# All eight second-layer chunks of the last stage in three rounded passes

### What does this kernel compute?

```python
x = x + 0.5 * ffn(layernorm(x))
x = x + linear_attention(layernorm(x))      # 16 heads, 64 features, chunks of 128
x = x + 0.5 * ffn(layernorm(x))

def ffn(x):                                 # 8 experts: 1 clean, 7 alike with perturbed weights
    h = normalise(x) * gamma + beta
    probs = softmax(h @ Wr + br)
    y[e] = gelu(x @ W1[e] + b1[e]) @ W2[e] + b2[e]      # 128 -> 512 -> 128
    return sum(probs[e] * y[e])
```

### What was edited?

Chunks 0 and 4 join the others: ScalarE casts them, VectorE makes their low parts, and TensorE takes the three-pass branch of `ffn_output`. GpSimd keeps chunks 1 and 7. Nothing else is moved.

```diff
-        HIGH_ACT, HIGH_DVE, LOW_POOL, LOW_DVE = (1, 2, 3, 5, 6, 7), (), (1, 7), (2, 3, 5, 6)
+        HIGH_ACT, HIGH_DVE, LOW_POOL, LOW_DVE = tuple(range(K2)), (), (1, 7), (0, 2, 3, 4, 5, 6)
@@ VectorE, ffn_body
                 dve.wait_ge(rstd2_ready, t + 1)
                 if not last:
                     stats(n + 1, following)
+                hid_low(u, 0)
 
                 dve.wait_ge(z_psum, t + 1)
                 step = Steps(dve, z_step, 3 * u)
@@
                 if not first:
                     add_expert(t - 1, 1, u - 1)
                 hid_low(u, 3)
-                if 4 in HIGH_DVE:
-                    hid_high(u, 4)
-                    hid_low(u, 4)
+                hid_low(u, 4)
                 if first:
                     attn_finished(NT - 2, NT - 2)
```

### What did one profiled run look like?

How to read it: one execution, slowest core, us unless ns; L and a number is a source line. 1 busy time by engine, 2 the same in 40 slices (tenths; PEclk the granted TensorE clock), 3 DMA queues, 4 the chain that set the end, 5 groups by cost and what they waited for, 6 DMA issues and landing times.

```text
span 902.1 us, 25153 instructions
## 1 busy us (share of the span) xinstructions
PE 875.8 (97%) x8466; PEld 625.5 (69%) x8466; DVE 692.1 (77%) x1906; ACT 572.5 (63%) x1075; POOL 385.0 (43%) x506
## 2 busy tenths in 40 slices
PE   5999999999999999999999999999999999999997
PEld 3555555566666777777877777777876777777775
DVE  7999988855476678878777778788759777777775
ACT  3665566654555666665666656666546777787775
POOL 5776764400001123221221122222117888888884
PEclk9999999999999999999999999999999999999999
DMA  9000000000003444444333334434400000000000
GB/s 239 13 1 0 12 0 0 1 0 0 0 5 89 119 107 107 118 116 116 99 98 98 98 98 114 116 97 114 118 27 22 24 23 12 23 23 12 23 23 25
DMA packets 46793, 52.60 MB, mean 58 GB/s; under 512 B 8032, under 2 KB 25952, under 8 KB 46752
## 3 DMA queue, kind: packets, MB, share of 16 engines
q1 hardware_dynamic: 45456, 52.06, 22.1%
q10 hardware_dynamic: 1296, 0.01, 0.1%
HBM read 5.58 MB, written 4.19 MB: 11 GB/s over the span
## 4 chain that ended last, share of the span: by engine, by line
PE 83%; ACT 5%; POOL 4%; DVE 4%; issue 2%; DMA 1%; SPq 0%; POOLq 0%; ACTq 0%; DVEq 0%
PE bank L1630 13%; PE bank L1663 6%; PE bank L1478 6%; PE bank L1641 6%; PE bank L1383 5%; PE bank L1385 5%; PE bank L1384 5%; PE bank L1611 4%; PE bank L1430 4%; PE bank L1546 3%; PE bank L1666 3%; PE bank L1378 3%; PE bank L1542 2%; PE bank L1544 2%; PE bank L1543 2%; PE bank L1603 2%
## 5 line engine op out<-in xcount | busy, mean ns | idle before, releaser
L1193 DVE TENSOR_TENSOR aw<-bank,causal 128x512 f32<-128x512 f32 x256 | 159.1, 682 | 47.9 <-PE bank L1630 46.7
L1630 PE MATMUL bank<-qf,kf 64*128 64x128 f32 x2048 | 136.4, 280 | 2.8 <-DVE kf L1243 2.6
L1630 PEld LDWEIGHTS bank<-qf,kf 64*128 64x128 f32 x2048 | 124.2, 189 | 20.6 <-issue 8.2
L591 ACT COPY aw<-bank 128x512 f32<-128x512 f32 x128 | 68.8, 590 | 81.3 <-PE bank L1641 81.2
L765 POOL TENSOR_TENSOR anTl<-xnT,anTh 128x512 fp32r<-128x512 f32 x14 | 18.0, 1287 | 200.2 <-ACT anTh L613 200.2
L574 ACT ACTIVATE qf<-bank 128x512 f32<-128x512 f32 x128 | 69.4, 595 | 51.9 <-PE bank L1611 51.8
L746 POOL TENSOR_TENSOR ez<-two,z 128x32 f32<-128x32 f32 x16 | 93.8, 5866 | 8.0 <-DVE z L1156 8.0
L1663 PE MATMUL bank<-aw,v_aug 128*32 128x256 f32 x1024 | 80.2, 385 | 0.0
L1430 PE MATMUL bank<-qf,w_clean 128*128 128x512 f32 x128 | 68.8, 622 | 0.0
L1641 PE MATMUL bank<-qf,kf 64*128 64x128 f32 x1024 | 68.1, 272 | 0.0
L717 POOL TENSOR_TENSOR var_eps<-mean_var,eps_tile 128x4 f32<-128x4 f32 x48 | 10.4, 217 | 134.6 <-DVE mean_var L941 134.5
(11 more groups left out here) (241 smaller groups left out, 2184.5 us busy)
## 6 DMA issues: line engine op xcount, KB each, us to landing
qk_stack<-qk_high SPq DMA_DIRECT2D x128, 128.0 KB, 2.7
qk_stack<-qk_low SPq DMA_DIRECT2D x128, 128.0 KB, 2.7
den<-ctxT SPq DMA_DIRECT2D x32, 128.0 KB, 2.0
ctxv<-ctxT SPq DMA_DIRECT2D x32, 128.0 KB, 2.0
out_x<-x_all SPq DMA_DIRECT2D x16, 256.0 KB, 2.3
x_all<-in_L_attn_x SPq DMA_DIRECT2D x7, 512.0 KB, 7.2
x_all<-in_L_attn_x SPq DMA_DIRECT2D x2, 256.0 KB, 4.8
w_clean<-in_L_ffn_W SPq DMA_DIRECT2D x2, 256.0 KB, 4.4
```

Of the source, the lines that this page charges most:

```text
L591: nc.scalar.copy(aw[g % 2][:, :, e, :, P:S], CROSS_BANK[e][:, :].rearrange("p (b y t) -> p b y t", b=NSEQ, y=2)).then_inc(cross_ready, 1)
L1193: V.tensor_tensor(blocks, DIAG_BANK[b][e][:, :].rearrange("p (y k t) -> p y k t", y=2, k=2), causal[:, :].unsqueeze(1).unsqueeze(1).to_bro ...
L1630: last = mm(DIAG_BANK[b][e][:, at:at + P], k[rows, cols], q[rows, cols], start=True, stop=True)
```

### What were the times without the change?

| what | before |
|---|---|
| time, median of three | 903.3 us (903.04 to 905.7) |
| the profiled execution, its span | 903.79 us, 902.1 us |
| busy share of the span: TensorE, VectorE, ScalarE, GpSimd | 97%, 77%, 63%, 43% |
| chain that ended last, TensorE's share | 83% |
| last stage: cast to a high part (L479), mean | 618 ns |
| last stage: subtraction by VectorE (L1139), by GpSimd (L736), mean | 693 ns, 1291 ns |
| 760 to 880 us: TensorE's transpose (L1391) waits for ScalarE (L475) | 4.6 us, 9 times |
| granted TensorE clock, mean | 0.997 of full speed |

### What did the forecast say?

TensorE was taken to set the last stage's pace, with hardly a gap between weight loads. Two exchanges in each of 16 tiles at 0.18 us gave 5.8 us less: 897.4 us forecast, range 895.8 to 900.4 us.

### Did it help?

New time over old: 0.996, so close to no change.

| what | before | after |
|---|---|---|
| time, median of 20 runs each, on the same chip | 903.99 us | 900.47 us |
| ratio to before, 95% interval | 1 | 0.996 [0.995, 0.997] |
| span of the profiled execution | 902.1 us | 899.1 us |

The kernel became faster, by 3.5 us. The prediction had 5.8 us. By the ratio the 903.3 us of the times before become 899.7 us, near the upper end of the predicted range. Lines of the file moved down by one in number: L1384 and L1383 of after are L1385 and L1384 of before, L1541 to L1543 are the three passes by W2, and L1566 is the transpose of the logits, of which each tile has one. Its start serves here as the mark of a tile. VectorE's scaling of the logits moved the other way, from L1153 to L1154.

What follows compares the result with a forecast made beforehand.

Steps and rivals of the forecast that it cites:

- The exchange: TensorE, last stage: replacing one plain float32 product by three rounded passes takes 0.18 us from its stream, 1.33 to 1.15 us.
- The slack of the other engines in a steady tile: Casts (0.62 us each) fit ScalarE's gelu waits of 0.71 and 1.04 us; subtractions (0.69 us) VectorE's 1.25 and 0.86 us.
- The rival: Chunk 4's cast delays ScalarE; TensorE stands 0.62 us at the clean transpose, 907.5 us; chance of slower by over 0.3%: 0.03.
- The step that failed: Last stage: 2 x 16 x 0.18 = 5.8 us, all on the path; little off for the first tile, where VectorE finishes attention.

### Why was the prediction right about the exchange and wrong about the size?

- **The exchange.** A plain product of chunk 0 or 4 against three rounded passes was put at 0.18 us on TensorE's path. It is that: from the third tile of the stage on, a tile takes 13.36 us where it took 13.71 us, 0.35 us for two exchanges, and with either chunk changed alone it takes 13.52 or 13.54 us. From the third tile's transpose of the logits to the last tile's, thirteen tiles on, it is 884.48 - 706.29 = 178.19 us before and 881.69 - 708.04 = 173.65 us after, 4.54 us less.
- **The slack of the other engines in a steady tile.** It was forecast that the two casts and two subtractions fit into waits of ScalarE and VectorE. They do: VectorE's wait at the logits shrank from 1.25 to 0.52 us, and ScalarE's ahead of the sixth gelu from 1.04 to 0.23 us, with no new wait of TensorE.
- **The rival.** It was feared that the added cast of chunk 4 would hold up ScalarE, and with it TensorE at the transpose of the clean output. That did not come about: the wait there is 4.6 us in nine tiles before and after.
- **The step that failed: all 16 tiles were priced by one tile in the middle of the stage, with nothing taken off for the first.** The prediction named VectorE's other work in that tile and said that little was taken off for it. But 903.3 us less the 5.8 us of 32 exchanges is 897.5 us, and the forecast was 897.4 us: it was not priced at all. In the first tile VectorE also sums the attention's last outputs and takes a reciprocal of a whole tile. It was busy for 15.71 of 16.07 us there, against 10.61 of 13.71 us in a steady tile. The two subtractions stand ahead of the sum that TensorE's transposes wait for, and make them start 1.08 us later; with chunk 4 alone in three passes they start 0.63 us later, with chunk 0 alone 0.49 us. So the first tile takes 16.94 us, not 16.07 us less two exchanges.
- **The aftermath.** In the second tile TensorE waits 0.56 us for GpSimd's low part of chunk 1, where it did not wait before, and the tile takes 14.27 us, not 13.36 us. GpSimd itself is not behind: it sits idle for 4.35 us until VectorE has the statistics that its next sum reads. These two lines, before and then after, are that sum in the timeline of GpSimd:

```profile
693.07 0.20 POOL L717 TENSOR_TENSOR var_eps<-mean_var,eps_tile 128x4 f32<-128x4 f32 x1 [3.54 <-DVE mean_var L941]
```

```profile
694.69 0.56 POOL L717 TENSOR_TENSOR var_eps<-mean_var,eps_tile 128x4 f32<-128x4 f32 x1 [4.35 <-DVE mean_var L941]
```

  Counted from the second tile's transpose of the logits it starts 694.69 - 693.77 = 0.92 us behind, where it started 693.07 - 692.57 = 0.50 us behind, and it takes 0.36 us longer.
- **The range.** By the measured ratio the time is 899.7 us, inside the range of 895.8 to 900.4 us, but only because the upper end left 3 us of room. So far it was luck, as none of this room was worked out from the first tile.

The main cause of the gain is the shorter stream of TensorE in the later tiles, 4.5 us. The main cause of its falling short is VectorE, which is full in the first tile: the first two tiles give back 0.87 + 0.55 = 1.42 us, where they were to bring about 0.7 us. The difference of the two profiled spans is 3.0 us. It is made up of these two and of two small terms: the execution after was already 0.33 us behind at the stage's first product (672.42 us against 672.09 us), ahead of any work that was changed, and it won 0.21 us behind the last tile's transpose of the logits. The sum is -4.54 + 1.42 + 0.33 - 0.21 = -3.00 us. Runs show the first tile's part: with that tile left as before and the change in the other 15, the kernel took 898.48 us, 4.7 us less than the 903.18 us of before on that chip, and the first two tiles 16.09 and 13.80 us. With the change in the first tile alone it took 904.13 us, ratio 1.0013 [0.9999, 1.0028], and that tile 16.94 us.

The same two runs part what is lost in the second tile. With the first tile left as before, the second takes 13.80 us with both exchanges in it, 0.44 us more than the 13.36 us of a later tile: this is its own loss. With the change in the first tile alone it takes 14.01 us, 0.29 us more than the 13.72 us of before: this is the first tile's delay. The full change loses 14.27 - 13.36 = 0.91 us, so that 0.18 us are left, which come only where both meet.

What stays open: how the second tile's own 0.44 us divides between VectorE and GpSimd. With the first tile left as before, TensorE's weight loads wait there for both, 0.26 us for GpSimd's low part and 0.34 us for VectorE's normalised rows, and no run took the one without the other.

### What carries over to other kernels?

Price a change in a loop by its first and last round too: read each engine's busy time there from a table of stretches, since the first round of a stage often still carries the end of the one before, and work that is free in the middle can be on the path there. Work that is put in front of an engine's other work delays all of it in the same order, so ask what another engine waits for behind it. Where one round has no room, leave that round as it was: with the first tile left as before, the first two tiles took 16.09 + 13.80 = 29.89 us, where the uniform change took 16.94 + 14.27 = 31.21 us. The times of the two kernels point the same way, 4.7 us won against 3.5 us, but their intervals overlap (ratios 0.9923 to 0.9966 and 0.995 to 0.997). The second tile had no use of the change either, 13.80 us against 13.72 us; leaving it as before too was not tried.

### What did the runs show of the hardware that was not expected?

A small operation of GpSimd takes longer while VectorE's subtraction runs. In the first tile GpSimd's sum of the variance and the constant took 0.20 us before. After the change it starts inside the subtraction of chunk 0 and ends just behind it. Timeline of the kernel after, GpSimd and then VectorE:

```profile
677.83 0.56 POOL L717 TENSOR_TENSOR var_eps<-mean_var,eps_tile 128x4 f32<-128x4 f32 x1 [1.40 <-DVE mean_var L941]
```

```profile
677.67 0.66 DVE L1139 TENSOR_TENSOR qk_stack<-qf,qk_stack 128x512 fp32r<-128x512 f32 x1
```

The subtraction ends at 677.67 + 0.66 = 678.33 us, the sum at 677.83 + 0.56 = 678.39 us. In each of the 15 tiles in which GpSimd has this sum it takes 0.55 or 0.56 us after the change, and took 0.20 us before. With chunk 0 alone in three passes the sum of the first tile also takes 0.56 us, and with chunk 4 alone, where VectorE has no subtraction at that place, 0.20 us. The Trainium skill, in "SBUF — State Buffer", section "Who interferes with whom", says that a VectorE instruction with two inputs in SBUF contends with a GpSimd instruction that reads SBUF, and that the one which issues later waits for the other to end. The trace agrees, with 0.56 us against 0.20 us. With the operations behind it, 1.06 and 1.34 us where they took 1.01 and 1.28 us, this makes GpSimd's low part of chunk 1 late by about 0.5 us in the first tile, and TensorE's wait for it 0.88 us where it was 0.26 us. There it does not set the time, since TensorE waits 0.93 us more for VectorE's sum behind it. In the second tile no such wait follows, and TensorE's 0.56 us for GpSimd are lost: a subtraction on VectorE can thus delay TensorE by way of a third engine.

The trace has it the other way round as well. At the end of the first tile after the change, VectorE's subtraction of chunk 6 starts while GpSimd is at the low part of chunk 7, and takes 1.79 us. Before the change VectorE's started first, at 687.70 us against 687.89 us, and took 0.68 us. Timeline of GpSimd and then of VectorE:

```profile
688.83 1.50 POOL L736 TENSOR_TENSOR qk_stack<-qf,qk_stack 128x512 fp32r<-128x512 f32 x1 [0.34 <-ACT qk_stack L479]
```

```profile
689.10 1.79 DVE L1139 TENSOR_TENSOR qk_stack<-qf,qk_stack 128x512 fp32r<-128x512 f32 x1
```

GpSimd's ends at 688.83 + 1.50 = 690.33 us and VectorE's at 689.10 + 1.79 = 690.89 us, 0.56 us later.
